# The inverse root of a layer norm: GpSimd with a power of -0.5 in place of VectorE's first guess and scans

### Which function is being tuned?

```python
def step(h, _):                      # 30 times
    h = h + 0.01 * jnp.tanh(h)
    h = h * jax.nn.sigmoid(h)
    h = _layernorm(h, ln_w, ln_b)    # (h - mu) * rsqrt(var + 1e-5) * w + bias, over 128 channels
    h = jnp.einsum('bsc,dc->bsd', h, W) + b
...
x = x + gnn(_layernorm(x), adj, ...)     # 4 relations: masks(adj) @ x @ weight, summed, plus bias
x = x + ffn(_layernorm(x), ...)          # the 30 steps
```

### What was edited?

The four VectorE operations of a root go. GpSimd makes a root in two operations on 128 x 4 elements: epsilon and the factor on the variance, then a `tensor_tensor` with a power of -0.5. On GpSimd the roots stand ahead of the bias additions of their step; the four additions of the bias to x1 move from before the steps to behind the bias additions of steps 1 to 4. The memsets of the scans' tables go, and some of VectorE's work in the start part is reordered.

```diff
-            def root_step(n, w, k):
...
-                    ts(v, moment(w, 2), P * EPS, None, ALU.add).then_inc(root_op[w], 1)
...
-                    ts(y.bitcast(I32), v4.bitcast(I32), -0.5, MAGIC, ALU.mult, ALU.add).then_inc(root_op[w], 1)
...
-                    nc.vector.tensor_tensor_scan(d_block[:, w], first, second, 0.0, ALU.mult, ALU.add).then_inc(
-                        root_op[w], 1)
...
-                    nc.vector.tensor_tensor_scan(root[:, w], d_block[:, w], coefs[:, factor_of(n)], 0.0, ALU.mult,
-                                                 ALU.add).then_inc(root_op[w], 1)
...
+            def make_root(n, w):
+
+                pool.wait_ge(stats_ready[w], (n + 1) * PER_WAVE)
+                nc.gpsimd.tensor_scalar(spread[:, w], moment(w, 2), P * EPS, 1.0 / (P * ROOT_FACTORS[factor_of(n)] ** 2),
+                                        ALU.add, ALU.mult).then_inc(spread_ready[w], 1)
+                pool.wait_ge(spread_ready[w], n + 1)
+                nc.gpsimd.tensor_tensor(root[:, w], spread[:, w], minus_half[:], ALU.pow).then_inc(root_ready[w], 1)
+
+            make_root(0, 0)
             pool.wait_ge(adj_loaded[1], 16)
             nc.gpsimd.tensor_copy(adj_b[:, PER_WAVE:], adj_in[:, PER_WAVE:]).then_inc(adj_cast[1], 1)
+            make_root(0, 1)
...
+            make_root(1, 0)
+            make_root(1, 1)
+
+            def x1_with_bias(j):
+                pool.wait_ge(b_raw_ready, 1)
...
             for i in range(STEPS):
+                for w in range(WAVES):
+                    make_root(FIRST_STEP + i, w)
                 for g in BY_ACT:
                     add_bias(i, g)
+                if 1 <= i <= DUOS:
+                    x1_with_bias(i - 1)
...
-                g_stats(i, 0)
-                g_stats(i, 1)
-                g_stats(i, 2)
-                root_step(n, 0, 0)
-                g_stats(i, 3)
-
-                for k in range(3):
-                    root_step(n, 0, k + 1)
-                    root_step(n, 1, k)
-                result(i, 1)
-                root_step(n, 1, 3)
-                for g in (0, 2, 4, 7, 6):
+                for j in range(DUOS):
+                    g_stats(i, j)
+                for g in (1, 0, 2, 4, 7, 6):
                     result(i, g)
```

More of the change, by code:

```diff
@@ L52 @@
 HSCALE = 100.0
[L63 to L69, removed]
 FIRST_STEP = 2
@@ L80, in factor_of @@
     return 3 if n == LAST_ROOT else min(n, FIRST_STEP)
-def root_ops(n):
-    return ROOT_OPS * (n + 1)
 WARM_AT_START = 11
@@ L156, in build, with moment @@
         st = sb("st", [P, DUOS, 6])
[L157 to L160, removed]
+        spread = sb("spread", [P, WAVES, WAVE])
+        minus_half = sb("minus_half", [P, WAVE])
+        root = sb("root", [P, WAVES, WAVE])
         mean_r = sb("mean_r", [P, WAVES, WAVE])
-        def blocks(t):
-            return t.rearrange("p (g k) -> p g k", k=BLOCK)
+        def moment(w, k):
+            v = st[:, w * PER_WAVE:(w + 1) * PER_WAVE, :].rearrange("p j (g k) -> p (j g) k", k=3)
+            return v[:, :, k]
         def root_of(g):
-            at = (g % WAVE) * BLOCK + ROOT_AT
-            return root[:, g // WAVE, at:at + 1]
+            return root[:, g // WAVE, g % WAVE:g % WAVE + 1]
         ps = ctx.enter_context(nc.psum_tensor("ps", [P, 8, BANK], FP32))
@@ L200, in build @@
         zeroed = sem("zeroed")
-        scan_ready = sem("scan_ready")
         gw_scaled = sem("gw_scaled")
@@ L224, in build @@
         stats_ready = sems("stats_ready", WAVES)
-        root_op = sems("root_op", WAVES)
+        spread_ready = sems("spread_ready", WAVES)
+        root_ready = sems("root_ready", WAVES)
         h_ready = sems("h_ready", DUOS)
@@ L272, in _ @@
             nc.gpsimd.memset(ident[:], 0.0).then_inc(zeroed, 1)
-            nc.gpsimd.memset(factors_terms[:], 0.0).then_inc(zeroed, 1)
-            nc.gpsimd.memset(coefs[:], 0.0).then_inc(zeroed, 1)
-            pool.wait_ge(zeroed, 3)
+            nc.gpsimd.memset(minus_half[:], -0.5).then_inc(zeroed, 1)
+            pool.wait_ge(zeroed, 2)
             nc.gpsimd.affine_select(out=ident[:], in_=ident[:], compare_op=ALU.not_equal, fill=1.0, base=0,
                                     pattern=[[-1, P]], channel_multiplier=1).then_inc(ident_ready, 1)
[L279 to L285, removed]
+            def make_root(n, w):
[5 more added lines that the diff above has]
+            make_root(0, 0)
             pool.wait_ge(adj_loaded[1], 16)
             nc.gpsimd.tensor_copy(adj_b[:, PER_WAVE:], adj_in[:, PER_WAVE:]).then_inc(adj_cast[1], 1)
+            make_root(0, 1)
             def with_bias(j):
@@ L302, in _ @@
                 with_bias(j)
-            pool.wait_ge(b_raw_ready, 1)
-            for j in range(DUOS):
+            make_root(1, 0)
+            make_root(1, 1)
+            def x1_with_bias(j):
+                pool.wait_ge(b_raw_ready, 1)
                 pool.wait_ge(x1_ready[j], 1)
@@ L380, in scaled_result @@
                 act.wait_ge(mm_ready[j], i + 1)
-                act.wait_ge(root_op[w], root_ops(FIRST_STEP + i))
+                act.wait_ge(root_ready[w], FIRST_STEP + i + 1)
                 nc.scalar.activation(V[:, j, e], result_ps(g), ACT.Copy, scale=root_of(g)).then_inc(scaled[g], 1)
@@ L401, in statistics @@
                     stats_ready[j // PER_WAVE], 1)
-            def moment(w, k):
-                v = st[:, w * PER_WAVE:(w + 1) * PER_WAVE, :].rearrange("p j (g k) -> p (j g) k", k=3)
-                return v[:, :, k]
             def mean_of(g):
                 return st[:, g // DUO, 3 * (g % DUO) + 1:3 * (g % DUO) + 2]
-            def root_step(n, w, k):
[L413 to L418, removed]
-                    ts(v, moment(w, 2), P * EPS, None, ALU.add).then_inc(root_op[w], 1)
[L420 to L426, removed]
-                    ts(y.bitcast(I32), v4.bitcast(I32), -0.5, MAGIC, ALU.mult, ALU.add).then_inc(root_op[w], 1)
-                elif k == 2:
-                    dve.wait_ge(root_op[w], root_ops(n - 1) + 2)
-                    nc.vector.tensor_tensor_scan(d_block[:, w], first, second, 0.0, ALU.mult, ALU.add).then_inc(
-                        root_op[w], 1)
-                else:
-                    dve.wait_ge(root_op[w], root_ops(n - 1) + 3)
-                    nc.vector.tensor_tensor_scan(root[:, w], d_block[:, w], coefs[:, factor_of(n)], 0.0, ALU.mult,
-                                                 ALU.add).then_inc(root_op[w], 1)
-            def root_steps(n, w, first, last):
-                for k in range(first, last + 1):
-                    root_step(n, w, k)
             def wait_root(n, w):
-                dve.wait_ge(root_op[w], root_ops(n))
+                dve.wait_ge(root_ready[w], n + 1)
             def x_stats(j):
@@ L451, in shift @@
                 wait_root(0, w)
-                stt(out=mean_r[:, w], in0=moment(w, 1), scalar=-1.0, in1=blocks(root[:, w])[:, :, ROOT_AT], op0=ALU.mult,
+                stt(out=mean_r[:, w], in0=moment(w, 1), scalar=-1.0, in1=root[:, w], op0=ALU.mult,
                     op1=ALU.mult).then_inc(shift_ready[w], 1)
@@ L477, in _ @@
             x_stats(1)
-            root_steps(0, 0, 0, 3)
             shift(0)
@@ L483, in _ @@
             high(1)
-            low(1)
             x_stats(2)
             x_stats(3)
-            for r in range(R):
-                root_step(0, 1, r)
-                masks(1, (r,))
+            low(1)
+            masks(1, range(R))
             shift(1)
@@ L517, in _ @@
             dve.wait_ge(fw_scaled, 2)
-            root_step(1, 0, 0)
             nc.vector.reduce_sum(w_mean[:], fw_w[:], AX.X).then_inc(w_mean_step, 1)
-            root_step(1, 0, 1)
             nc.vector.reduce_sum(b_sum[:], fw_b[:], AX.X)
-            root_step(1, 0, 2)
             dve.wait_ge(w_mean_step, 1)
             ts(w_mean[:], w_mean[:], 1.0 / P, None, ALU.mult).then_inc(w_mean_step, 1)
-            root_step(1, 0, 3)
             dve.wait_ge(w_mean_step, 2)
@@ L537, in _ @@
             x1_stats(3)
-            root_steps(1, 1, 0, 3)
             first_h(2)
```

### Where does the old version spend its time?

How to read it: one execution, slowest core, us unless ns; L and a number is a source line. 1 busy time by engine, 2 the same in 40 slices (tenths; PEclk the granted TensorE clock), 3 DMA queues, 4 the chain that set the end, 5 groups by cost and what they waited for, 6 DMA issues and landing times.

```text
span 175.6 us, 3800 instructions; the slowest of 8 cores (171.8 to 175.6 us)
## 1 busy us (share of the span) xinstructions
PE 164.3 (94%) x1084; PEld 133.9 (76%) x1084; DVE 158.1 (90%) x665; ACT 140.4 (80%) x441; POOL 36.0 (21%) x103
## 2 busy tenths in 40 slices
PE   7687889999999999999999999999999999999970
PEld 7464878878777787888877778888888777787860
DVE  1974999999999999999999999999999999999990
ACT  3593338888899888888889988888888999888860
POOL 4106531211122222222112222222211122222220
PEclk9999999999999999999999999999999999999996
DMA  4710000000000000000000000000000000000003
GB/s 122 204 37 10 6 0 2 0 6 0 2 0 4 0 0 4 0 4 0 0 0 6 0 2 0 4 2 0 0 0 4 2 2 0 4 0 0 2 3 120
DMA packets 1893, 2.41 MB, mean 14 GB/s; under 512 B 208, under 2 KB 1104, under 8 KB 1872
## 3 DMA queue, kind: packets, MB, share of 16 engines
q1 hardware_dynamic: 1872, 2.16, 4.2%
HBM read 1.64 MB, written 0.52 MB: 12 GB/s over the span
## 4 chain that ended last, share of the span: by engine, by line
PE 80%; DVE 6%; DMA 5%; SPq 2%; ACT 2%; issue 1%; POOL 0%; DVEq 0%
PE ps L668 31%; PE ps L657 18%; PE ps L653 15%; PE ps L662 15%; DMA fb_row<-in_L_ffn_b 5%; DVE st L400 2%; ACT T L365 1%; SPq L246 1%; PE ps L609 1%; DVE factors_terms L427 1%; SPq L257 1%; DVE H L509 1%; DVE o_sb L561 1%; DVE root L434 1%; DVE x L499 0%
## 5 line engine op out<-in xcount | busy, mean ns | idle before, releaser
L668 PE MATMUL ps<-w_eff,g_t 128*128 128x128 f32 x480 | 61.2, 281 | 0.0
L668 PEld LDWEIGHTS ps<-w_eff,g_t 128*128 128x128 f32 x480 | 55.8, 192 | 1.9
L314 POOL TENSOR_TENSOR H<-V,b_row 128x128 f32<-128x128 f32 x58 | 26.1, 455 | 116.3 <-ACT V L382 116.3
L561 DVE SCALAR_TENSOR_TENSOR H<-ps,root,b_row 128x128 f32<-128x128 f32 x174 | 49.6, 341 | 0.0
L400 DVE BATCH_NORM_STATS2 st<-G 128x6 f32<-128x256 f32 x120 | 45.1, 424 | 4.4 <-ACT G L370 2.3
L365 ACT ACTIVATE T<-H 128x256 f32<-128x256 f32 x120 | 43.2, 407 | 4.8 <-DVE H L509 3.9
L657 PE MATMUL ps<-T,ident 128*128 128x256 f32 x120 | 41.8, 430 | 0.1
L653 PE MATMUL ps<-H,ident 128*128 128x256 f32 x120 | 38.6, 403 | 0.5 <-DVE H L509 0.5
L374 ACT COPY g_t<-ps 128x256 f32<-128x256 f32 x120 | 35.9, 396 | 0.0
L382 ACT ACTIVATE V<-ps,root 128x128 f32<-128x128 f32 x60 | 22.0, 367 | 15.0 <-PE ps L668 12.6
L662 PE MATMUL ps<-ident,G 128*128 128x128 f32 x240 | 32.3, 278 | 0.0
(11 more groups left out here) (49 smaller groups left out, 66.7 us busy)
## 6 DMA issues: line engine op xcount, KB each, us to landing
adj_in<-in_adj SPq DMA_DIRECT2D x2, 256.0 KB, 4.4
out<-o_sb SPq DMA_DIRECT2D x2, 256.0 KB, 3.5
x_in<-in_x SPq DMA_DIRECT2D x2, 128.0 KB, 3.0
x_in<-in_x SPq DMA_DIRECT2D x1, 256.0 KB, 5.1
gw_sb<-in_L_gnn_weight SPq DMA_DIRECT2D x1, 256.0 KB, 5.8
fw_sb<-in_L_ffn_W SPq DMA_DIRECT2D x1, 64.0 KB, 4.8
gb_row<-in_L_gnn_bias SPq DMA_DIRECT2D x1, 64.0 KB, 7.1
lnw_row<-in_L_ffn_ln_w SPq DMA_DIRECT2D x1, 64.0 KB, 8.2
```

The lines of the kernel that those rows point to most:

```text
L314: nc.gpsimd.tensor_tensor((o_sb if final else H)[:, j, e], V[:, j, e], x1b[:, j, e] if final else b_row[:], ALU.add).then_inc(biased[g], 1)
L561: done = stt(out=(o_sb if final else H)[:, j, e], in0=result_ps(g), scalar=root_of(g), in1=x1b[:, j, e] if final else b_row[:], op0=ALU.mu ...
L668: last = nc.tensor.matmul(result_ps(j * DUO + e), g_t[:, j, e], w_eff[:], start=True, stop=True)
```

### How fast was the old version?

| | before |
|---|---|
| time, median of 3 runs | 177.14 us (176.79 to 177.47) |
| profiled execution, span of the slowest core | 175.6 us |
| the 8 cores in it | 171.8 to 175.6 us |
| TensorE matmul busy | 164.3 us (94%) |
| VectorE busy | 158.1 us (90%) |
| ScalarE busy | 140.4 us (80%) |
| GpSimd busy | 36.0 us (21%) |
| VectorE: first operation, guess, two scans, 64 of each | 10.6, 11.2, 14.1 and 14.6 us |
| VectorE: statistics of G (120) and results (174) | 45.1 and 49.6 us |
| chain that ended last, by engine | PE 80%, DVE 6%, DMA 5% |

### What was predicted before the run?

The prediction took a loop through TensorE and ScalarE, 4.84 us a step, to bound the steps, with almost no gain there. The start's gain gave 177.1 - 1.1 = 176.0 us, range 174.6 to 183.0.

### Faster or slower?

Run time went up by 11.7%.

The kernel takes 198.12 us (median, 197.35 to 198.89) against 177.24 us before (median of four, 177.14 for the first three): a ratio of 1.1175 with a 95% interval of 1.1124 to 1.1225, or 20.9 us more. The forecast was 176.0 us with a range to 183.0. Ratios and intervals leave out executions with a lowered clock on one die, of which there was one in all that follows, at 192.41 us (the kernel with wave 1's root back on VectorE, four cores at a clock of 0.81 to 0.86). The profiled execution has a span of 195.2 us on its slowest core, against 175.6 us.

The account below looks back on a forecast made before the run.

Parts of the forecast that it names:

- the term for the power: GpSimd's power on four elements was estimated at 0.3 to 0.5 us, making a root 0.5 to 0.8 us.
- The threshold: In the steps, two roots in a row on GpSimd are both in time up to about 1 us each.
- The way it named to a slower kernel: A 1.2 us power makes wave 1's root 0.9 us late in 30 steps, about 204 us; chance of slower 0.36.
- VectorE beside the loop: In the steps, removing eight small VectorE operations, about 1.6 us per step, gains almost nothing; the loop runs through TensorE and ScalarE.
- VectorE's results went in the pace of the multiplies: In the steps, VectorE's results were said to follow the multiplies' pace; no size given.
- The gain at the start: Before the steps, the last root saves about 0.7 us, the first about 0.2, with slightly earlier weights' centring 1.1 us together.

### Why was the prediction wrong?

**The main cause.** GpSimd takes 1.01 us for a power of four elements per partition, and it makes two of them one after the other in each step. The second wave's root (that of graphs 4 to 7) is therefore complete 2.2 us behind the start of the multiplies, where ScalarE could use it at 1.6. ScalarE waits 0.76 us for it in each of the 30 steps, and a step takes 5.52 us in place of 4.84. With the power exchanged for an addition, all else as in the kernel after, the kernel took 177.36 us, a ratio of 0.9992 to the kernel before. With the second wave's root alone put back on VectorE it took 177.67 us, though a power of 1.02 us still stood in every step. The two runs together show that the loss comes from the power's length, taken twice in a row. Why the power is so long inside GpSimd no run shows.

**Where the prediction failed: the term for the power.** It estimated 0.3 to 0.5 us for the power, so 0.5 to 0.8 us for a root; measured are 1.01 and about 1.3 us. The estimate began from what an addition leaves for four elements, some 185 ns (measured 201 ns), and put 0.1 to 0.3 us on top of it, for which it had no row. But an addition costs about 1.7 ns per element of a partition ((221 - 201) / 12) and the power 158 ns, some ninety times as much. No row of the profile before held a power, and the row of the additions can't bound it from above. The Trainium skill, page "GPSIMD Engine Reference", section "3.1 Elementwise — side-by-side cycle accounting", gives about 2.6 cycles per element for a `tensor_tensor` addition, at the 1.2 GHz of the same section an estimated 2.2 ns; the trace agrees, since (725 - 455) / 128 is 2.1 ns from the bias additions of 128 and 256 elements. That is a figure of the addition, and the runs show that it doesn't carry over to another function in the same instruction.

**The threshold held, as far as the runs test it.** The prediction said that two roots in a row stay hidden up to about 1 us each, since the first is wanted 1.18 us and the second 1.6 us behind the multiplies. At 1.3 us the first still is in time (ScalarE's first scaled result waits for TensorE at 1.18 us, as before) and the second is not; at 0.5 us, with the addition, both are. No run stands between the two. The way it named to a slower kernel, a long power that makes the second root late in each of the 30 steps, is what happened. At 1.2 us for the power it priced the delay at 0.9 us a step and the kernel at 204 us; at 1.01 us the delay measured is 0.7 us a step and 20.9 us in all. Its own sum gives 0.55 us for a root of 1.3 us (2 x 1.3 - 0.45 - 1.6). What it left out is the handovers: GpSimd begins the first root 0.35 us ahead of the multiplies, not 0.45, and ScalarE starts 0.09 us behind the second. The case was given a chance of 0.36, less than a gain, and the range ended at 183.0.

**VectorE beside the loop: borne out.** The prediction expected almost nothing from the 1.6 us of VectorE's work that goes from each step. With the power exchanged for an addition VectorE is 21.3 us less busy (136.8 against 158.1), and a step takes 4.85 us as before. One reading beside it was off, that VectorE's results went in the pace of the multiplies. Before the change VectorE was never idle ahead of them (0.0 us before 174 results). With the addition they start 0.74 us behind the multiplies instead of 1.03 and wait 14.4 us in all for TensorE, and the last ends at 2.69 instead of 2.79: almost nothing is won.

**The gain at the start: not had.** The prediction took 0.7 us from the last root ahead of the steps and 1.1 us in all. From the start of the last statistics to the shift that needs the root is 1.84 us after the change (22.61 to 24.45) and was 1.87 us before (22.18 to 24.05), so a power as long as that gives nothing back. With an addition it is 1.04 us (23.77 to 24.81), so this piece does shorten by 0.8 us with a quick root. Not all of that is the root's own work. In the kernel before, VectorE's first guess took 0.63 us here, against a median of 0.16 for its 64 executions, and it ended 0.04 us behind GpSimd's additions of the bias to x1, which the change moves away:

```profile
20.64 2.80 POOL L307 TENSOR_TENSOR x1b<-x,b_raw 128x256 f32<-128x256 f32 x4 [2.11 <-DVE b_raw L531]
...
22.85 0.63 DVE L427 TENSOR_SCALAR factors_terms<-factors_terms 128x16 int32<-128x16 int32 x1
```

So 0.47 of the 1.41 us that the prediction read as the root's were this stretch. The time is that of the slowest core, and the cores' starts differ: in the profiled executions the steps' first multiplies start at 25.54 to 27.99 us on the eight cores of the kernel before and at 25.66 to 27.94 with the addition, and the first use of the adjacency's first half, which waits for its load, at 4.86 to 8.33 us before. Over the ten runs with the addition and 19 of the kernel before, the mean span of the eight cores is 173.25 against 173.80 us, 0.55 us less (95% interval 0.31 to 0.79), and the longest 175.04 against 175.22, 0.2 us less and within the noise. About half of the 1.1 us is thus there on the average core with a quick root, and the metric does not show it; how much of it is the root and how much the moved additions is not shown.

### What carries over to other kernels?

Before moving a function to another engine, measure that very function at its real width; the time of an addition on the same shape says nothing of it. Then ask not only whether one is in time, but how many of them that engine has to make in a row before the last consumer's deadline. The share of an engine's busy time doesn't answer that: GpSimd was busy for 57% of the span and still set the pace, while VectorE at 90% before the change didn't. Joining several such operations in one saves only their fixed part and takes the early start from the first consumer: one power on 8 elements (1.65 us, behind all statistics) made the kernel 214.45 us, and two on 4 (2 x 1.01 us, the first early) 198.12 us.

### What did the runs show of the hardware that was not expected?

- A power in GpSimd's `tensor_tensor` takes 562, 708, 1022, 1647 and 2919 ns on 1, 2, 4, 8 and 16 float32 elements of 128 partitions: about 400 ns and 158 ns per element. Additions on 4 and 16 took 201 and 221 ns.
- It is as long with an exponent of 1 (1022 ns) or a base of 1 (1017 ns) as with a base of 0.05 and an exponent of -0.5 (1022 ns).
- A power on GpSimd beside the busy other engines didn't lengthen the step: with one of 1.02 us in each, the step took 4.85 us, and VectorE's guess took 0.18 us while the power ran.
- Additions on GpSimd beside it did stretch a small VectorE operation. In the kernel before, on each of the eight cores, one of the last root's first two operations ahead of the steps took 0.41 to 0.63 us instead of their medians of 0.17 and 0.16, and ended 0.02 to 0.04 us behind the end of GpSimd's four additions on 128 x 256 elements (2.8 us). VectorE's statistics ran beside the same additions in their usual 0.43 us. Which operations are held up, and by what, is not shown.
